# First 512 tokens ahead through norms and experts 0 and 1, in pieces of 512 columns

**Profiler page.** The page is one execution under the profiler, slowest core; times in us unless marked ns, Lnnn a source line. Parts: engine busy times, 40 slices in busy tenths (PEclk is TensorE's granted clock), DMA queues, the critical chain, the costliest instruction groups (busy, mean ns, idle before and its releaser), DMA issues.

```text
span 165.0 us, 2689 instructions
## 1 busy us (share of the span) xinstructions
PE 152.6 (92%) x948; PEld 110.8 (67%) x948; DVE 120.5 (73%) x266; ACT 95.2 (58%) x131; POOL 35.3 (21%) x44
## 2 busy tenths in 40 slices
PE   7999699999899899979999999899899899999970
PEld 2457266676647668567888688688688688688850
DVE  1699974677788767975594984976957958958781
ACT  4044143142455697993868678677777767768600
POOL 7860001813034200000520500500402304100000
PEclk9999999999999999999999999999999999999996
DMA  3993000260000000000699230030120000000006
GB/s 101 240 229 116 2 0 4 91 167 0 0 2 4 2 0 0 0 4 7 221 457 374 93 127 4 23 104 0 46 81 0 0 0 0 0 0 0 4 2 127
DMA packets 11541, 10.86 MB, mean 66 GB/s; under 512 B 1749, under 2 KB 10242, under 8 KB 11274
## 3 DMA queue, kind: packets, MB, share of 16 engines
q1 hardware_dynamic: 10474, 10.19, 20.4%
q10 hardware_dynamic: 1056, 0.52, 1.2%
HBM read 10.15 MB, written 0.56 MB: 65 GB/s over the span
## 4 chain that ended last, share of the span: by engine, by line
PE 50%; DVE 26%; ACT 9%; issue 8%; DMA 3%; DVEq 1%; SPq 0%; ACTq 0%
DVE h_lo L860 10%; PE ps L1259 6%; PE ps L1261 5%; PE ps L1260 5%; PE ps L1087 5%; PE ps L999 4%; ACT h_hi L516 4%; PE ps L1182 4%; PE ps L1183 4%; PE ps L1184 4%; DMA comb_all<-in_x 3%; DVE part_all L912 2%; PE ps L1070 2%; ACT h_f L512 2%; PE ps L1148 2%
## 5 line engine op out<-in xcount | busy, mean ns | idle before, releaser
L860 DVE TENSOR_TENSOR h_lo<-h_f,h_hi 128x1024 fp32r<-128x1024 f32 x30 | 43.3, 1448 | 13.9 <-ACT h_hi L516 13.9
L512 ACT ACTIVATE h_f<-ps,b_now 128x1024 f32<-128x1024 f32 x30 | 33.6, 1120 | 22.7 <-PE ps L1184 17.4
L362 POOL TENSOR_TENSOR w_lo<-raw,w_hi 128x1024 fp32r<-128x1024 f32 x8 | 20.2, 2526 | 88.7 <-DVE w_hi L685 88.7
L516 ACT ACTIVATE h_hi<-ps,b_now 128x1024 fp32r<-128x1024 f32 x30 | 33.3, 1110 | 0.0
L1259 PE MATMUL ps<-h_hi,w_hi 128*128 128x512 f32 x64 | 26.1, 407 | 2.0 <-DVE h_lo L860 2.0
L1182 PE MATMUL ps<-n_hi,w_hi 128*128 128x512 f32 x64 | 25.4, 398 | 1.4 <-ACT h_hi L516 1.4
L1261 PE MATMUL ps<-h_lo,w_hi 128*128 128x512 f32 x64 | 25.3, 396 | 0.0
L1183 PE MATMUL ps<-n_hi,w_lo 128*128 128x512 f32 x64 | 25.3, 395 | 0.0
L1260 PE MATMUL ps<-h_hi,w_lo 128*128 128x512 f32 x64 | 25.2, 394 | 0.0
L1184 PE MATMUL ps<-n_lo,w_hi 128*128 128x512 f32 x64 | 25.0, 390 | 0.0
L1259 PEld LDWEIGHTS ps<-h_hi,w_hi 128*128 128x128 f32 x64 | 12.0, 188 | 7.0 <-DVE h_lo L860 4.1
(11 more groups left out here) (188 smaller groups left out, 201.1 us busy)
## 6 DMA issues: line engine op xcount, KB each, us to landing
raw<-in_L_ffn_w SPq DMA_DIRECT2D x16, 256.0 KB, 3.0
comb_all<-comb_dram SPq DMA_DIRECT2D x1, 3072.0 KB, 11.6
comb_all<-comb_dram SPq DMA_DIRECT2D x1, 1024.0 KB, 4.5
comb_all<-in_ctx ACTq DMA_DIRECT2D x2, 256.0 KB, 5.4
comb_all<-in_x SPq DMA_DIRECT2D x2, 256.0 KB, 4.6
x<-in_x SPq DMA_DIRECT2D x2, 256.0 KB, 5.6
out<-y SPq DMA_DIRECT2D x4, 128.0 KB, 2.5
onw<-n_L_xattn_outnorm_weight SPq DMA_DIRECT2D x1, 64.0 KB, 3.5
```

The source lines that it names most:

```text
L362: pool.tensor_tensor(w_lo[:, slot, :], raw[:, slot, :], w_hi[:, slot, :].bitcast(F32), ALU.subtract).then_inc(s["p_wlo"], 1)
L512: act.activation(h_f[:, g % 2, :], src, ACT.Silu, bias=bias)
L516: act.activation(h_hi[:, g % 4, :], src, ACT.Silu, bias=bias).then_inc(s["a_hi"], 1)
L860: dve.tensor_tensor(h_lo[:, g % 4, :], h_f[:, g % 2, :], h_hi[:, g % 4, :].bitcast(F32), ALU.subtract).then_inc(s["v_lo"], 1)
```

**Starting point.**

| | before |
|---|---|
| median of three runs | 166.54 us |
| profiled execution, its own time | 167.04 us |
| its span | 165.0 us |
| mean granted clock, share of full | 0.992 |
| TensorE busy | 152.6 us, 92% |
| VectorE busy | 120.5 us, 73% |
| ScalarE busy | 95.2 us, 58% |
| GpSimd busy | 35.3 us, 21% |
| broadcast read of the first two experts' weights, issue to landing | 4.5 us |

**Computes.**

```python
# x: 1024 tokens x 128. ctx_1024: the same. 8 heads of 16, 8 experts with F = 512.
x = x + _L0_xattn_ref(_layernorm(x), ctx_1024, ctx_1024, ...)   # gated linear attention, head norm
x = x + _L0_ffn_ref(_layernorm(x), ...)

def _L0_ffn_ref(x, g1, be1, mix_w, mix_b, g2, be2, router_w, w1, b1, w2, b2):
    res = x
    n = layer_norm(x, g1, be1)
    x = res + n + (n @ mix_w + mix_b)
    res = x
    n = layer_norm(x, g2, be2)
    flat = n.reshape(-1, D)
    probs = jax.nn.softmax(flat @ router_w, axis=-1)
    topw, topi = jax.lax.top_k(probs, 2)
    combine = jnp.sum(jax.nn.one_hot(topi, E) * topw[..., None], axis=1)
    h = jax.nn.silu(jnp.einsum('td,edf->tef', flat, w1) + b1)
    y = jnp.einsum('tef,efd->ted', h, w2) + b2
    return res + jnp.einsum('te,ted->td', combine, y)
```

**Modification.** The first 512 tokens go through both layer norms before the second 512, and then through experts 0 and 1 in pieces of 512 columns, in a ring of three PSUM banks. The second half's norms, mixing and routing are issued between these pieces, and its own eight pieces follow. GpSimd computes `h_lo` for the first half's eight pieces and for the second half's first four; VectorE does the other four. VectorE makes the second half's two inverse roots itself, from the bits of the number (`rsqrt_here`), where ScalarE's Ln and Exp gave the first guess before. The fp32 sum `x_mid` of the first half moves from GpSimd to VectorE, and the second half's `y0` too. Expert 2's first two chunks are issued after experts 0 and 1 are complete, and the second of them waits for `weigh_first`. The expert loop from there on keeps its order.

```diff
-T_BANK, Z_BANK = (2, 7), (3, 3, 4, 5)
-EARLY, LAST = 2, NX * FC - 1
-RS_WRITTEN = [0, 1, 2, 4, 5, 7, 8, 9]
-FILL_WARM, FILL_Q, FILL_GATES, FILL_A, FILL_SUMS, FILL_HEADS, FILL_NORMS, FILL_Z, FILL_ROUTE, FILL_UP = 30, 5, 7, 3, 4, 19, 1, 1, 4, 3
+T_BANK, Z_BANK = (2, 7), (3, 4, 5, 5)
+LAST = NX * FC - 1
+RING = (2, 0, 1)
+Y_BANK = ((3, 7), (4, 5))
+RS_WRITTEN = [0, 1, 2, 4, 5, 6]
...
+            first_norm()
+            def low_piece(half, n):
+                cols = slice(512 * half, 512 * half + 512)
+                pool.wait_ge(s["a_hi"] if half else s["a_p"], n + 1)
+                if n >= 4:
+                    pool.wait_ge(s["t_down"] if half else s["t_pd"], n - 3)
+                pool.tensor_tensor(h_lo[:, n % 4, cols], h_f[:, n % 2, cols], h_hi[:, n % 4, cols].bitcast(F32),
+                                   ALU.subtract).then_inc(s["v_lo"] if half else s["p_lo"], 1)
+            for n in range(2 * FC):
+                low_piece(0, n)
+            for n in range(FC):
+                low_piece(1, n)
...
+        def piece_bank(half, n):
+            return RING[(2 * FC * half + n) % 3]
...
+            def piece(half, n):
+                cols = slice(512 * half, 512 * half + 512)
+                act.wait_ge(s["t_up"] if half else s["t_pu"], n + 1)
+                src, bias = ps[:, piece_bank(half, n), :], b1_now[:, n // FC, n % FC:n % FC + 1]
+                if n % FC == 0:
+                    act.wait_ge(s["v_b1"], n // FC + 1)
+                if n >= 2:
+                    act.wait_ge(s["v_lo"] if half else s["p_lo"], n - 1)
+                act.activation(h_f[:, n % 2, cols], src, ACT.Silu, bias=bias)
+                if n >= 4:
+                    act.wait_ge(s["t_down"] if half else s["t_pd"], n - 3)
+                act.activation(h_hi[:, n % 4, cols], src, ACT.Silu, bias=bias
+                               ).then_inc(s["a_hi"] if half else s["a_p"], 1)
...
             rsqrt_guess(3, 3, 8)
+            act.wait_ge(s["v_mr1"], 1)
+            centre(nrow, [x_mid[:, t] for t in (0, 1)], mr1[:, 0, 1], r1[:, 0, 1], 2, s["a_nrow"])
+            affine_t(0, n_t, G1_AT, s["t_nrow"], s["a_nt"])
             squares(1)
             rsqrt_guess(2, 4, 32)
-            act.wait_ge(s["v_mr1"], 1)
-            centre(nrow, [x_mid[:, t] for t in range(4)], mr1[:, 0, 1], r1[:, 0, 1], 4, s["a_nrow"])
-            affine_t(0, n_t, G1_AT, s["t_nrow"], s["a_nt"])
-            rsqrt_guess(4, 5, 8)
-            act.wait_ge(s["v_mr1"], 2)
-            centre(nrow[:, 4:8], [x_mid[:, t] for t in (4, 5)], mr1[:, 1, 1], r1[:, 1, 1], 2, s["a_nrow"])
-            affine_t(1, n_t, G1_AT, s["t_nrow"], s["a_nt"])
-            rsqrt_guess(5, 6, 4)
+            rsqrt_guess(5, 5, 4)
+            act.preload_act_table_set("silu_and_others")
             act.wait_ge(s["v_mr2"], 1)
-            centre(zn, [z_tile(t) for t in range(4)], mr2, r2, 4, s["a_zn"])
-            rsqrt_guess(6, 7, 4)
+            centre(zn, [z_tile(t) for t in (0, 1)], mr2, r2, 2, s["a_zn"])
+            affine_t(0, n2_hi, G2_AT, s["t_n2"], s["a_n2"])
             affine_t(0, n2, G2_AT, s["t_n2"], s["a_n2"])
-            act.wait_ge(s["v_mr2"], 2)
-            centre(zn[:, 4:8], [z_tile(t) for t in (4, 5)], mr2[:, 4:8], r2[:, 4:8], 2, s["a_zn"])
-            affine_t(0, n2_hi, G2_AT, s["t_n2"], s["a_n2"])
+            for n in range(2 * FC):
+                piece(0, n)
+                if n == 3:
+                    affine_t(1, n_t, G1_AT, s["t_nrow"], s["a_nt"])
             affine_t(1, n2, G2_AT, s["t_n2"], s["a_n2"])
             affine_t(1, n2_hi, G2_AT, s["t_n2"], s["a_n2"])
+            act.preload_act_table_set("exp_and_others")
             act.wait_ge(s["v_rt"], 2)
             act.activation(rt[:, 1], rt[:, 0], ACT.Exp).then_inc(s["a_rexp"], 1)
             act.preload_act_table_set("silu_and_others")
+            for n in range(2 * FC):
+                piece(1, n)
...
+            def rsqrt_here(u, n, dst):
+                bits, r0, h, t = rs_bits[:, u - 4 if u == 4 else 1, 0:n], rs_0[:, u, 0:n], rs_h[:, u, 0:n], rs_t[:, u, 0:n]
+                v, q = rs_in[:, u, 0:n], rs_q[:, u, 0:n]
+                k.wait()
+                k.mark(dve.tensor_scalar(bits, v.bitcast(mybir.dt.int32), 1, None, ALU.arith_shift_right))
+                k.then(dve.tensor_scalar(h, v, -27.0 / 1024, None, ALU.mult))
+                k.then(dve.tensor_scalar(r0.bitcast(mybir.dt.int32), bits, -1.0, float(0x5f3759df), ALU.mult, ALU.add))
+                k.then(dve.tensor_tensor(t, r0, r0, ALU.mult))
+                k.then(dve.tensor_tensor(t, t, v, ALU.mult))
+                k.then(dve.scalar_tensor_tensor(out=t, in0=t, scalar=-10.0 / 3, in1=t, op0=ALU.add, op1=ALU.mult))
+                k.then(dve.scalar_tensor_tensor(out=q, in0=t, scalar=5.0, in1=r0, op0=ALU.add, op1=ALU.mult))
+                k.then(dve.tensor_tensor(t, q, q, ALU.mult))
+                k.then(dve.tensor_tensor(t, t, h, ALU.mult))
+                k.then(dve.scalar_tensor_tensor(out=dst, in0=t, scalar=0.5625, in1=q, op0=ALU.add, op1=ALU.mult))
...
             heads_norm(0, 2)
             weigh(5)
             heads_scale(0, 2)
+            heads_add(0)
             weigh(6)
+            norms_stats(0)
             weigh(7)
-            dve.wait_ge(s["p_xmid"], 1)
-            norms_stats(0, 3)
+            norms_out(0)
             heads_centre(1)
             heads_norm(1, 4)
-            norms_out(0, 3)
+            mixed_stats(0)
+            mixed_out(0)
             heads_scale(1, 4)
-            second_heads_add()
-            norms_stats(1, 5)
-            norms_out(1, 5)
-            mixed_stats(0, 6)
-            mixed_out(0, 6)
-            mixed_stats(1, 7)
-            mixed_out(1, 7)
+            heads_add(1)
             low_n2(0)
+            residual(0)
+            norms_stats(1)
+            norms_out(1)
+            second_norm()
+            mixed_stats(1)
+            mixed_out(1)
             residual(1)
-            def h_low(g_base, g):
-                n = g_base + g
-                dve.wait_ge(s["a_hi"], n + 1)
-                if not (isinstance(g_base, int) and n < 4):
-                    dve.wait_ge(s["t_down"], n - 3)
+            low_n2(1)
...
+            def weigh_first():
+                dve.wait_ge(s["t_down"], FC)
+                for half in range(2):
+                    cols = slice(512 * half, 512 * half + 512)
+                    dve.scalar_tensor_tensor(out=acc[:, cols], in0=ps[:, Y_BANK[0][half], :],
+                                             scalar=vecs_t[:, B2_AT:B2_AT + 1], in1=comb_all[:, 0, cols],
+                                             op0=ALU.add, op1=ALU.mult).then_inc(s["v_comb_e"], 1)
...
                 dve.wait_ge(s["t_combt"], 4 * (half + 1))
-                dve.tensor_copy(comb_t[:, 512 * half:512 * half + 512], ps[0:NX, 4 + half, :]
-                                ).then_inc(s["v_combt"], 1)
-            h_low(0, 4)
+                dve.tensor_copy(comb_t[:, 512 * half:512 * half + 512], ps[0:NX, 6, :]).then_inc(s["v_combt"], 1)
+            def low_piece(n):
+                dve.wait_ge(s["a_hi"], n + 1)
+                dve.wait_ge(s["t_down"], n - 3)
+                dve.tensor_tensor(h_lo[:, n % 4, 512:TOK], h_f[:, n % 2, 512:TOK], h_hi[:, n % 4, 512:TOK].bitcast(F32),
+                                  ALU.subtract).then_inc(s["v_lo"], 1)
+            low_piece(FC)
             w_high(2, 0)
-            h_low(0, 5)
-            h_low(0, 6)
+            for n in range(FC + 1, 2 * FC):
+                low_piece(n)
             dve.wait_ge(s["comb_first"], 16)
-            weigh_y(0, 0, acc)
-            h_low(0, 7)
+            weigh_first()
...
+            def piece_up(half, n):
+                if half == 0 and n % FC == 0:
+                    pe.wait_ge(s["v_whi"], n // FC + 1)
+                    pe.wait_ge(s["p_wlo"], n // FC + 1)
+                if half == 0 and n == 0:
+                    pe.wait_ge(s["v_n2lo"], 1)
+                elif half and n == 0:
+                    pe.wait_ge(s["v_n2lo"], 2)
+                m = 2 * FC * half + n
+                if m >= 3:
+                    if m - 3 < 2 * FC:
+                        pe.wait_ge(s["a_p"], m - 2)
+                    else:
+                        pe.wait_ge(s["a_hi"], m - 3 - 2 * FC + 1)
+                up_half(*w1_parts(n // FC, n % FC), piece_bank(half, n), half
...
+            def piece_down(half, n):
+                pe.wait_ge(s["v_lo"] if half else s["p_lo"], n + 1)
+                if n == 0:
+                    if half:
+                        pe.wait_ge(s["a_n2"], 4)
+                    else:
+                        pe.wait_ge(s["v_base"], 1)
+                elif half and n == FC:
+                    pe.wait_ge(s["v_base"], 2)
+                down_half(n // FC, n % FC, n, half, Y_BANK[n // FC][half]).then_inc(s["t_down"] if half else s["t_pd"], 1)
+            piece_up(0, 0)
+            piece_up(0, 1)
```

(144 more changed lines are left out.)

140 lines of the change are left out of this document (47 added, 93 removed).

**After the run.** New time over old: 1.0817, so slower.

| | before | after |
|---|---|---|
| median of ten runs each | 166.52 us | 180.42 us |
| ratio after to before | | 1.0817, interval 1.0778 to 1.0856 |
| profiled execution, its own time | 167.04 us | 183.78 us |
| its span | 165.0 us | 182.1 us |
| mean granted clock in it | 0.992 | 0.957 |

The change makes the kernel 8.2% slower. Medians here are of all executions, ratios of the undisturbed ones. So positions in this trace are read from its first expert matmul on.

What follows compares the result with a forecast made beforehand. TensorE was taken to bound the kernel from the first expert matmul, the norms before it. Expert 2's second chunk 6.5 us later, less 1.4 and about 1 us, gave 4 net: 166.5 + 4 = 170.5 us, range 166.3 to 174.0.

Steps and rivals of the forecast that it cites:

- The direction: Whole kernel: it was forecast to get slower, with chance 0.78, against 0.14 for faster.
- the earlier start: Ahead of the experts: the first expert matmul comes at about 57.3 us instead of 62.33, 5 us earlier.
- the second half's chain on VectorE: Between the first half's expert pieces: second-half work up to its first piece, forecast to cost only about 2 us of waiting.
- the work moved between the expert matmuls: Experts 0 and 1: second half's bias, transposes, mixing and both routings, some 6.2 us of TensorE, no longer hidden ahead.
- The charged wait: Second half's first expert piece: waits for the router's exponential, a table load, ScalarE and GpSimd, about 2 us.
- Experts 0 and 1 end near 89: End of experts 0 and 1: near 89 us, without the two pieces of expert 2 interleaved before.
- The combining weights: Start of expert 2: weights land near 92.5 us; its second chunk awaits expert 0's weighing, starting about 94, 6.5 us later.
- A credit of 2.4 us: From expert 2's second chunk on: 1.4 us of down matmuls already done and about 1 us of a collision, taken off.

**Why the prediction was wrong.**

The prediction was 170.5 us, slower by 4 us; the kernel took 180.4 us, slower by 13.9 us. The direction and the earlier start were right. The step that failed is the second half's chain on VectorE: left out was that VectorE's small operations wait out GpSimd's passes. That is the main cause of the miss, and with 4.1 to 6.5 us it is, beside the work moved between the expert matmuls (about 6 us, which was forecast), the largest part of the measured outcome.

**The start: right.** The first expert matmul was forecast at 57.3 us, 5 us earlier. In two kernels with the same front it is at 57.4. In the profiled execution of the change it is at 61.79, with the clock at half ahead of it; the spans of most other executions, 177.3 to 177.9 us, fit 57.4 and the 120.3 us that follow.

**Work moved between expert matmuls, 6.2 us: borne out by rows, not isolated by a run.** In the kernel with the roots in PSUM the second half's bias, its transposes, the mixing and both routings take about 6 us of TensorE between the experts.

**The second half's chain on VectorE: this step failed.** The prediction charged about 2 us for the second half's start, and nothing for a slower chain ahead of it; that leaves VectorE's small operations at the 0.16 to 0.2 us of the profile before. The charged wait came as forecast, 1.74 us, but the chain ahead of it did not. In the first root three operations of eight columns took 1.12 to 1.22 us each where a GpSimd pass was under way, and so did the one right behind it. The root's ten operations and that one took 6.2 us together, where they take 2.0 us when GpSimd is idle. One operation of four columns in the second root took 1.18 us, and three of 64 columns in the choice of experts took 0.96 to 1.20 us. Behind the first root TensorE did 0.16 us of work in 2 us, and was then granted 1.2 GHz instead of 2.4 for about 3 us.

Two tests show this as the cause. With GpSimd's pass cut from 512 to 32 columns and nothing reordered, the time from the first expert matmul to the end fell from 120.3 to 113.8 us, in both of two builds; their whole times, 178.4 and 176.7 us, say less, as clearing the tile cost time ahead of the experts. With GpSimd untouched and the roots' inputs kept so that no operation after the first guess reads two SBUF operands, at three more operations each, the time from the first expert matmul to the end was 116.2 us and the kernel took 175.7 instead of 180.4 us. A third run shows what does not help: with the low parts put on VectorE the waits in the roots were gone too, but the time stayed at 180.4 us, since low parts in VectorE's queue waited for ScalarE and held up what stood behind them. So taking the passes off GpSimd is no cure by itself.

The profile before had the warning:

```profile
91.46 2.42 POOL L362 TENSOR_TENSOR w_lo<-raw,w_hi 128x1024 fp32r<-128x1024 f32 x1 [7.92 <-DVE w_hi L685]
...
92.49 2.47 DVE L860 TENSOR_TENSOR h_lo<-h_f,h_hi 128x1024 fp32r<-128x1024 f32 x1
```

A 1,024-column low part, 1.2 us by itself, took 2.47 us where it met GpSimd's 2.42 us weight pass. The prediction counted that as a collision in the expert loop, and did not ask which operations would meet the twelve new passes. The Trainium skill says in SBUF — State Buffer, "SBUF: two separate sides", that VectorE and GpSimd share a port pair as an exclusive lock, which a VectorE operation with two SBUF inputs needs against a GpSimd operation that reads SBUF, and that the one that comes second blocks for the whole instruction of the other. By that rule, the trace agrees: 0.17 us in a gap or with an input in PSUM, 1.2 us behind a pass.

**Experts 0 and 1 end near 89: missed by 9 us.** Seen from the first expert matmul they end 40.9 us later, at 98.3 with the usual start. About 5.5 us of this are there before the second half's first down matmul (27.2 us after the first expert matmul; the forecast, worked back from 89 by 13 half-chunks of 0.7 us and 0.9 us of weight transposes, was 21.7). Another 3.1 us are two waits for VectorE's own low parts. For the first, 1.37 us, the low part stands in VectorE's queue behind the copy of the combining weights, which waits for their transposes; it is a matter of order, and no pass holds it up. For the second, 1.70 us, it stands behind GpSimd's 2.75 us weight pass. Both waits are there unchanged in the kernel with the low-part passes cut.

**The combining weights: right in kind, hidden in fact.** They were forecast to land near 92.5 and to set expert 2's second chunk at 94; they landed at about 98.3 and it came at 99.8 on the same scale. With VectorE's tail reordered, TensorE waited 1.64 us for the weighing and the chunk stood where it was. With the wait taken away as well (expert 0's weighting left out), the chunk came 1.8 us earlier and the kernel was no faster. Low parts, weights and the refilled pipeline lie so close together there that none is worth its own length.

**A credit of 2.4 us that was not there.** The prediction took off 1.4 us for down matmuls already done and 1 us for a collision ahead. From expert 2's second chunk to the end it is 77.5 us before and 77.9 after: the two chunks without down matmuls between them make TensorE wait 0.77 us for ScalarE, and the collision comes again, with 1.13 us of TensorE's wait where it was 0.43.

The sum: 5.8 us on the chunk's start and 2.8 us on what follows make 8.6 of the 9.9 us by which the prediction was short. Of the remaining 1.3 us, 0.5 is that the profiled execution before took 167.0 us where the median is 166.5, and 0.5 is time outside the span, 2.0 us before and 2.5 after; the rest is open. Of the 13.9 us, VectorE's waits behind the twelve low-part passes explain 4.1 us by the run with the roots in PSUM, which leaves the waits in the choice of experts in place, and at most 6.5 us by the run with the passes cut, of which up to 1.6 us is the shorter pass itself. The weight pass is in neither figure. The kernel with the roots in PSUM and the tail reordered is still 4.5% (3.7 to 5.3%) slower than the kernel before, and cannot be told apart from the one with the roots in PSUM alone (5.1%, 4.2 to 5.9%); how that splits between the moved work and the end of experts 0 and 1 was not separated by a run.

**What to carry to other kernels.**

Before giving a pass over SBUF to GpSimd, list what VectorE does in that time: every operation there with two SBUF inputs, however small, may cost the length of the pass; here a chain of eleven tiny ones took 6.2 us in place of 2.0. Keep one input of such a chain in PSUM, as one kernel here does (175.7 in place of 180.4 us), or place the pass where VectorE has long operations that read PSUM, which no run here tried. And where a stage moves from ahead of TensorE's work into it, the forecast must hold up each engine's queue in order, since with three limits this close the removal of one gave no gain.

**What the runs showed of the hardware.**

A wait hits by operands, and a small operation is not spared. Eight-column VectorE operations with an input in PSUM kept 0.17 us in the middle of GpSimd's passes, and those with two SBUF inputs, or with one SBUF tile read twice, took 1.12 to 1.22 us. One SBUF input is no safeguard for wider operations: four of them on 128 columns, SBUF to SBUF, took 1.11 us with GpSimd idle and 2.09 us beside its passes.

The granted clock of TensorE was lost in two places. After the two nearly idle microseconds at 68 to 70 it was 0.50. From 44 to about 53 us it was 0.50 in the profiled execution of the change and 1.00 in that of the kernel with the roots in PSUM, whose program is the same up to there; the kernel before, with 19 dummy matmuls at 43.8 us where the change has 4, shows 1.00 in its profile. Whether the fewer dummies play a part was not tested.

A ScalarE table load took 1.28 us, and the next activation began 0.01 to 0.03 us behind it.
